# Score units of the missing kind issued beside the present one, at both ends of the causal part

## The diff under test

Where an item has only one kind of units, the other kind of the same item is now issued with it, into its own banks, and nothing reads it. A new semaphore, `beside`, counts the finished units of that sort at the start. Each such unit waits for the one before, and the transfer that writes the maxima into `qT`, and the first real key unit, wait for them.

```diff
@@ maxima_in (SyncE)
                 sp.wait_ge(S("ntr"), n + 1)
+                if n < LAG:
+                    sp.wait_ge(S("beside"), 8 * n + 8)
@@ query_scores
-                          kT[W * r:W * r + W, n % QDEPTH, g if layer == 0 else 0, 0:keys], ...
+                          kT[W * r:W * r + W, n % QDEPTH, g if layer_of(n) == 0 else 0, 0:keys], ...
@@ scores
-                old = n - LAG
+                old = n - LAG if has_keys else n
+                new = n if has_queries else old
                 if has_queries:
 ...
+                elif u == 0:
+                    pe.wait_ge(S("max"), 8 * 2 * NB)
+                if not has_keys and seen(8 * n + u):
+                    pe.wait_ge(S("beside"), 8 * n + u)
                 if has_keys:
+                    if 8 * old + u == 0:
+                        pe.wait_ge(S("beside"), 8 * LAG)
 ...
                 for r in range(2):
                     for j in range(2):
-                        if has_queries:
-                            mask(query_bank(2 * rp + r), (0, 2 * keys, QC * c), 0, 2 * rp + r, j)
-                        if has_keys:
-                            mask(key_bank(2 * kp + r), (0, 2 * qs, 0), 1, 2 * kp + r, j)
+                        mask(query_bank(2 * rp + r), (0, 2 * keys, QC * c), 0, 2 * rp + r, j)
+                        mask(key_bank(2 * kp + r), (0, 2 * qs, 0), 1, 2 * kp + r, j)
                 for k in range(2):
                     for r in range(2):
                         for j in range(2):
-                            if has_queries:
-                                last_q = query_scores(u, n, 2 * rp + r, j, k)
-                            if has_keys:
-                                last_k = key_scores(u, old, 2 * kp + r, j, k)
-                if has_queries:
+                            last_q = query_scores(u, new, 2 * rp + r, j, k)
+                            last_k = key_scores(u, old, 2 * kp + r, j, k)
+                if not has_keys:
                     last_q.then_inc(S("nat"), 1)
-                if has_keys:
+                    last_k.then_inc(S("beside"), 1)
+                else:
+                    if has_queries:
+                        last_q.then_inc(S("nat"), 1)
                     last_k.then_inc(S("t"), 1)
```

More of the change, by code:

```diff
@@ L703, in query_scores @@
                 return mm(query_bank(r)[QC * j:QC * j + QC, keys * k:keys * k + keys], qT[W * r:W * r + W, n % QDEPTH, g, QC * c:QC * c + QC],
-                          kT[W * r:W * r + W, n % QDEPTH, g if layer == 0 else 0, 0:keys], start=False, stop=True,
+                          kT[W * r:W * r + W, n % QDEPTH, g if layer_of(n) == 0 else 0, 0:keys], start=False, stop=True,
                           skip_group_check=True, tile_position=(W * r, QC * j))
```

## The program it belongs to

```python
logits = std_logits + plucker_bias * plucker_scale[None, :, None, None]   # layer 0
logits = jnp.where(causal[None, None], -jnp.inf, logits)
attn = jax.nn.softmax(logits, axis=-1)
out = jnp.einsum('bhij,bhjd->bhid', attn, v)
...
att = jnp.einsum('bthd,bsd->bhts', q, k) * scale                          # layer 1
att = jnp.where(causal[None, None], att, -jnp.inf)
att = jax.nn.softmax(att, axis=-1)
y = jnp.einsum('bhts,bsd->bthd', att, v).reshape(Bsz, Tlen, C)
```

## Baseline

| what | value |
|---|---|
| time, median of 3 runs | 2810.96 us (2807.0 to 2818.32) |
| the profiled execution: time, span | 2820.31 us, 2817.9 us |
| PE busy | 2587.0 us, 92% |
| DVE busy | 1798.9 us, 64% |
| ACT busy | 1635.7 us, 58% |
| query scores (L703), PE busy | 427.5 us, x8192 |
| key scores (L710), PE busy | 426.8 us, x8192 |
| masks (L696), PE busy | 160.5 us in nat, 160.3 us in t_ps, x2048 each |
| mean granted clock | 0.968 |

### Profiler output for the unedited kernel

One profiled execution on the slowest core, in us unless ns is written; L12 is line 12 of the kernel. 1 busy time (PEld: TensorE's weight loads), 2 busy tenths in 40 slices (PEclk: granted clock), 3 DMA queues, 4 the chain that ended last, 5 costly groups with the idle time before them and its releaser, 6 DMA issues. The chain is left out here.

```text
span 2817.9 us, 101483 instructions
## 1 busy us (share of the span) xinstructions
PE 2587.0 (92%) x42498; PEld 1780.9 (63%) x42498; DVE 1798.9 (64%) x3986; ACT 1635.7 (58%) x3364; POOL 1270.5 (45%) x941
## 2 busy tenths in 40 slices
PE   4999999998999999986999999979969999999799
PEld 3566666665556655554666666657846666666587
DVE  4577777763555555524777777747747777777576
ACT  1355555553545555534777787753347777777533
POOL 4444445540000000004777777743357777777444
PEclk9999999997999999977999999989989999999899
DMA  1000000000111111102111111113321111111144
GB/s 33 16 27 27 27 27 25 27 23 24 34 34 34 34 34 34 32 18 59 39 36 39 39 39 38 36 28 87 87 60 36 38 39 39 39 35 39 31 118 111
DMA packets 233940, 114.40 MB, mean 41 GB/s; under 512 B 90768, under 2 KB 223952, under 8 KB 233488
## 3 DMA queue, kind: packets, MB, share of 16 engines
q1 hardware_dynamic: 216080, 99.53, 13.6%
q10 hardware_dynamic: 17408, 8.39, 1.0%
HBM read 60.41 MB, written 29.36 MB: 32 GB/s over the span
## 5 line engine op out<-in xcount | busy, mean ns | idle before, releaser
L1181 ACT ACTIVATE pT<-t_ps 128x1024 f32<-128x1024 f32 (+3 forms) x512 | 360.6, 704 | 525.7 <-PE t_ps L710 525.7
L1437 DVE TENSOR_REDUCE negmax<-nat 128x4 f32<-128x1024 f32 (+3 forms) x512 | 418.6, 823 | 336.8 <-PE nat L703 333.2
L596 POOL TENSOR_TENSOR rot<-rot 128x512 f32<-128x512 f32 x256 | 323.9, 1277 | 335.9 <-DVE rot L1643 328.9
L703 PE MATMUL nat<-kT,qT 32*64 32x256 f32 (+1 forms) x8192 | 427.5, 318 | 0.3 <-issue 0.3
L710 PE MATMUL t_ps<-qT,kT 32*64 32x256 f32 (+1 forms) x8192 | 426.8, 317 | 0.9 <-issue 0.9
L1316 ACT ACTIVATE wprobs<-nat,wbias,q_rn 128x128 f32<-128x128 f32 x1024 | 371.9, 477 | 4.7 <-DVE wbias L1670 4.7
L532 POOL TENSOR_TENSOR rstd<-vare,neg_half 128x2 f32<-128x2 f32 x64 | 45.0, 703 | 616.0 <-DVE vare L1487 616.0
L703 PEld LDWEIGHTS nat<-kT,qT 32*64 32x64 f32 x8192 | 253.7, 136 | 63.2 <-issue 9.9
L710 PEld LDWEIGHTS t_ps<-qT,kT 32*64 32x64 f32 x8192 | 253.4, 135 | 5.9 <-issue 4.7
L1665 DVE TENSOR_REDUCE wnegmax<-nat 128x8 f32<-128x1024 f32 x128 | 155.9, 1218 | 119.2 <-PE nat L982 119.2
L696 PE MATMUL nat<-tri,ident_bf 64*64 64x128 bf16 x2048 | 160.5, 229 | 59.5 <-issue 47.7
(11 more groups left out here) (164 smaller groups left out, 5714.7 us busy)
## 6 DMA issues: line engine op xcount, KB each, us to landing
wv<-wv SPq DMA_DIRECT2D x128, 130.0 KB, 2.3
hx<-h_d SPq DMA_DIRECT2D x96, 128.0 KB, 2.7
x_d<-res SPq DMA_DIRECT2D x64, 128.0 KB, 2.6
h_d<-hy SPq DMA_DIRECT2D x64, 128.0 KB, 1.8
hs<-h_d SPq DMA_DIRECT2D x96, 64.0 KB
xt<-in_x SPq DMA_DIRECT2D x32, 128.0 KB, 2.2
qT<-negmax_T SPq DMA_DIRECT2D x256, 4.0 KB
xr<-in_x SPq DMA_DIRECT2D x32, 128.0 KB, 2.1
```

The source lines that it names most:

```text
L596: tt(rot[:, t, a], rot[:, t, a], rot2[:, t, a], ALU.add).then_inc(S(f"c_rs{t}{a}"), 1)
L703: return mm(query_bank(r)[QC * j:QC * j + QC, keys * k:keys * k + keys], qT[W * r:W * r + W, n % QDEPTH, g, QC * c:QC * c + QC], kT[W * r: ...
L1181: nc.scalar.activation(pT[:, n % 2, p0:p0 + 4 * qs].rearrange("p (r s) -> p r s", r=2), key_ps[:, :, 0:2 * qs], ACT.Exp).then_inc(S("e"), 1)
L1437: v.tensor_reduce(negmax[:, 2 * rp:2 * rp + 2, :, c], query_ps[:, 2 * rp:2 * rp + 2, 0:2 * keys].rearrange("p r (k s) -> p r k s", k=2), a ...
```

## Expected

It took TensorE at half clock to bound the first two items, and expected 2.4 GHz with the added units. Gains of 16 us at the start and 12 at the end, less 1 for waits, gave 27 us: 2784 us, range 2774 to 2800.

## On the chip

New time over old: 0.9929, so faster.

| | before | after |
|---|---|---|
| median of 4 runs | 2809.79 us (2807.0 to 2818.32) | 2788.43 us (2785.52 to 2793.35) |
| profiled execution: time, span | 2820.31 us, 2817.9 us | 2790.62 us, 2788.4 us |
| mean granted clock | 0.968 | 0.978 |

The kernel is 21.4 us faster; the ratio is 0.9929, with a 95% interval of 0.9903 to 0.9955.

A forecast was written before the change was run, and what follows sets the result against it.

The forecast's parts named there:

- TensorE bounds the start, at half speed: First two items: TensorE is the bound, busy 22.63 of 23.6 us in item 1's step, at 1.2 GHz instead of 2.4.
- The units beside cost almost nothing: 32 units with one kind of scores: added matmuls lie on the array's free half, cost almost nothing and keep 2.4 GHz.
- Start: First items: first 8 to 9 us stay slow, then steps gain about 5, 8 and 3 us, together 16 us.
- item 1's term: Item 1's step falls from 23.6 to about 15.5 us, then bounded by VectorE and the hand-overs: 8 us.
- The third step: Third step at the start: its slow first 8 us give back 3 us.
- End: End of the causal part: 25 us instead of 39.7 at the high clock, counted as 12 us for key banks alternating with ScalarE.
- The sum: Whole kernel: 16 us at the start plus 12 at the end minus 1 for waits, 27 us.
- The 1 us taken off for the new waits: New waits in 32 units: perhaps 0.1 us each, 3 us at most, taken off as 1 us.
- The stronger: Both ends: clock doesn't react; 32 times the extra matmul groups and waits, 0.25 us each, add 8 us: 2819 us; no separate chance.
- The weaker: Start or end: the clock recovers at one end alone, for 2796 us; no separate chance given.

## Looking back

### Why the prediction was right, and which of its terms were off

The main cause of the outcome is the clock of TensorE in the four items that have one kind of score units: query units alone in items 0 and 1, key units alone in items 62 and 63. A unit is four mask matmuls and 16 score matmuls; the score matmuls take two of the four row groups, blocks of 32 rows of TensorE's array. With the other two free TensorE ran at 1.2 GHz at the start, and at the end it fell to that about 5 us after the last unit with both kinds (from 1228.2 to 1233.3 us the clock was still 1.00). With matmuls on the free groups it rose to 2.4 GHz in item 0 and was there in items 1 and 62 throughout and in item 63 but for its last part. A step is the time from one item's eviction of the transposed tokens (`xnT`) to the next one's. The first two steps went from 23.6 and 23.8 us to 15.8 and 15.9 us, and the last two items' stretch from 79.7 to 67.1 us. This is shown: with those matmuls at the start alone the kernel took 2795.95 us against 2809.91, at the end alone 2798.45; with all the waits but only the masks beside, the steps stayed at 23.6 and 23.8 us (2808.24 us, one run); with the same matmuls on the row groups in use the steps grew to 34.1 and 32.4 us at the low clock, and the kernel took 2850.08 us (one run).

Forecast were 2784 us and a gain of 27 us; measured were 2788.43 us and 21.4 us, and 25.3 us in the later runs of the same kernel. Point by point:

- **TensorE bounds the start, at half speed.** Right. I had read the low clock from durations, since the profile's clock column said 1.00 there. In the kernel with units beside in items 0 and 62 only, the clock had been up and fell again; four transposes went from 0.66 to 1.11 us and the column showed 0.55. So the 1.00 ahead of the first change of the clock in a trace is not a measurement, and the mean granted clocks, 0.968 before and 0.978 after, leave out what the start gained.
- **The units beside cost almost nothing.** Right. At 2.4 GHz 16 query matmuls of 256 columns alone took 1.09 us (at 69.67 us, in the kernel with units beside in items 0 and 62 only), and 16 of each kind together took 1.11 us before (from 1193.94 to 1195.05 us, in item 62's query units). The Trainium skill ("TensorE: Matmul & The Clock Gate", Part 3 on packing small matmuls) says that matmuls on distinct row groups run concurrently; these two durations agree, and so do the turns that the same matmuls take once they share row groups. At the end, two exponentials that follow each other are 2.63 us apart with the query unit beside (1212.89 to 1215.52 us) and 2.56 us before while the clock was still up (1229.56 to 1232.12): 0.07 us for the one pair compared, about 1 us for 16 units by my estimate, if the others cost as much.
- **Start: 5 us in item 0's step, 8 in item 1's, 3 in the third, 16 us in all.** The sum was close (17.3 us) and so was item 1's term, the other two were not: 7.8, 7.9 and 1.7 us; their errors partly cancel, and that is luck. I took the time until the clock rises as 8 to 9 us, from the one rise in the trace of before. After the change the `w_qk` matmuls already ran fast 4.6 us behind the first unit with both kinds (52.3 to 56.9 us). The third step gave back less: of the 8 slow us only 4.6 lay in it (it began at 102.4 us, and the matmuls were fast from 107 us on). With the masks alone beside it was 18.1 us too, as the clock there was up by 102.7 us; so all of the 1.7 us may be where the rise happens to fall. Item 1's step came out at 15.8 us against the forecast 15.5. The forecast had VectorE and the hand-overs bound it; VectorE is busy 80% of it and TensorE 84%, and no run shows which of them bounds it.
- **End: 12 us.** Measured 12.5 us in the whole change and 12.3 us alone. Scaling the busy time with the clock gave 14.7 us (39.7 to 25 us), and about 2.7 us were taken off because TensorE and ScalarE take turns over the key banks. The trace shows the turns: in the window of item 62 after the change TensorE is busy 12.43 of 16.10 us, 77%, and waits 3.5 us for exponentials, while ScalarE waits 9.4 us for key scores. That they cost just 2.7 us was an estimate, and no run takes them away.
- **The sum.** The terms of the two ends hold to 1.3 us each (29.8 us in the pair of traces against 28), but the medians say 21.4 and 25.3 us. The profiled execution of before took 2820.31 us, 10 us above its median, and stretches that are the same in all kernels differ between traces by 4.5 us (layer 1), 6.6 us (change of layers) and 6.7 us (window and feed-forward parts). That scatter is enough for the gap. Part of it goes with the clock outside the four items: two executions of the same kernel after took 108.2 and 102.1 us for the change of layers at mean granted clocks of 0.84 and 0.92, and of nineteen executions of the kernel before the fastest (2801.41 us) had a mean clock of 0.977 and the slowest (2817.47 us) 0.970. Also, the interval of the later runs (0.9895 to 0.9949, 14.3 to 29.5 us) reaches over 21.4 us as well as nearly up to the traces' sum. Whether some 3 us are given back in layer 1, whose stretch was 489.8 us before and 491.2 to 494.3 us in all other kernels, stays open; the granted clock was 1.00 there in all of them. The 1 us taken off for the new waits was a guess, which no run measures by itself.
- **The rivals.** The stronger was that the clock doesn't react and the added work costs 8 us (2819 us), at 0.25 us per unit. The clock did react. No run shows the 0.25 us: the kernel with all the waits and the masks alone beside had the clock down and took 2808.24 us, so these two cost nothing that shows, and the one pair of units compared gave 0.07 us. The weaker was that the clock recovers at one end alone (2796 us). It is out: the start alone gained 14.0 us and the end alone 11.5 us.

The Trainium skill ("TensorE: Matmul & The Clock Gate", Part 1, on the clock gate) has the gate set by how busy TensorE has been lately, with the slow state as the default. The default agrees: the matmuls ahead of 52 us ran slow (`w_qk` 2.07 us at 26.2 and at 37.0 us). But by the profile's busy time the query-only steps (22.63 of 23.6 us) and the kernel with shared row groups (33.38 of 34.10 us) were busier than the fast steps of the whole change (13.26 of 15.80 us), and both were slow; here the measurements decide: being busy was not enough while half the row groups lay free. Whether the clock followed the row groups at work or the matmuls done per microsecond, which rise with them, stays open.

### What to carry to other kernels

Where small tiled matmuls leave row groups free and the granted clock is down although TensorE is busy, matmuls on the free groups whose results nobody reads can pay: they cost 0.07 us in the one pair of units compared here and took a third off each of the first two steps. Look for it where a software pipeline fills and drains, and read the clock from the duration of one matmul form at several times, not from the column, as long as no change of clock has been recorded. They must lie beside the real work, not behind it: the same matmuls on the occupied groups made the kernel 40 us slower. And compare stretches of the trace beside the times: nineteen executions of the kernel before lay between 2801.41 and 2817.47 us, further apart than the 14.0 and 11.5 us that the two ends gained.

### What the runs showed of the hardware

- TensorE stayed at 1.2 GHz through a stretch in which it was busy 98% of the time (33.38 of 34.10 us), and at 2.4 GHz through one in which it was busy 77% (12.43 of 16.10 us).
- With units beside in items 0 and 62 only, the clock fell 11.6 us after the first query unit alone (69.4 to 81.0 us), where projections and transposes stood between the units, but within 5 us at the end, where fewer did. It rose 4.6 us after the first unit with both kinds in the kernel after (51.9 to 56.5 us) and 8 us after it in the kernel before (99.0 to 107 us).
- Sixteen matmuls on half the tile positions and 32 on all of them both take 1.1 us at 2.4 GHz (1.09 and 1.11 us).
- At the change of layers the clock falls in every trace here, for longer in some than in others: mean granted clock 0.81 to 0.92 in that stretch, which takes 108.4 us at 0.81 and 102.1 us at 0.92.
